# Windowed attention with values as the stationary operand: two head pairs per 32-row strip, row sums by a constant matrix, no transposes before the projection

**Trace summary.** How to read it: one execution, slowest core, us unless ns; L and a number is a source line. 1 busy time by engine, 2 the same in 40 slices (tenths; PEclk the granted TensorE clock), 3 DMA queues, 4 the chain that set the end, 5 groups by cost and what they waited for, 6 DMA issues and landing times. The chain is left out here.

```text
span 1820.3 us, 53510 instructions
## 1 busy us (share of the span) xinstructions
PE 1474.0 (81%) x21475; PEld 930.1 (51%) x21475; DVE 991.4 (54%) x1379; ACT 772.1 (42%) x1039; POOL 376.5 (21%) x243
## 2 busy tenths in 40 slices
PE   1598888888898888597846998988898988977876
PEld 0266655556566666332324665665665666653332
DVE  7444434434444443499974444444444444418998
ACT  1344434434444443354423444444444444434443
POOL 3101111111111110256530111111111111004656
PEclk9996656555555655599975555565555565558999
DMA  5454435444444542022336544454444454400111
GB/s 203 129 128 121 128 98 127 108 108 107 108 116 119 128 119 73 1 69 99 109 112 160 122 111 113 122 125 114 111 113 111 123 127 116 108 19 13 58 46 69
DMA packets 169169, 190.78 MB, mean 105 GB/s; under 512 B 30208, under 2 KB 145280, under 8 KB 167936
## 3 DMA queue, kind: packets, MB, share of 16 engines
q1 hardware_dynamic: 168960, 187.58, 38.8%
HBM read 118.29 MB, written 67.11 MB: 102 GB/s over the span
## 5 line engine op out<-in xcount | busy, mean ns | idle before, releaser
L671 DVE TENSOR_REDUCE m_all<-ps 128x16 f32<-128x1024 f32 x256 | 312.2, 1220 | 371.8 <-PE ps L876 371.8
L910 PE MATMUL ps<-v_ext,work 128*64 128x18 f32 x8192 | 446.9, 262 | 60.2 <-ACT work L462 60.1
L910 PEld LDWEIGHTS ps<-v_ext,work 128*64 128x64 f32 x8192 | 419.1, 207 | 108.9 <-ACT work L462 72.2
L462 ACT ACTIVATE work<-ps,ws 128x1024 f32<-128x1024 f32 x256 | 284.4, 1111 | 303.7 <-PE ps L892 302.2
L382 POOL TENSOR_TENSOR g_lo<-work,g_hi 128x512 f16<-128x512 f32 x64 | 73.8, 1153 | 1145.8 <-ACT g_hi L507 1145.8
L838 PE MATMUL ps<-work,c_hi 128*128 128x512 f16 x384 | 151.2, 394 | 68.3 <-DVE work L758 68.2
L876 PE MATMUL ps<-k_bd,q_pl 48*64 48x128 f16 x4096 | 151.3, 289 | 18.4 <-DMA q_pl<-stack_scratch 11.1
L876 PEld LDWEIGHTS ps<-k_bd,q_pl 48*64 48x64 f16 x4096 | 94.5, 144 | 136.9 <-issue 133.5
L698 DVE BATCH_NORM_STATS2 st<-img (+1 forms) x64 | 44.4, 693 | 212.4 <-POOL img L387 212.4
L758 DVE TENSOR_TENSOR work<-work 128x640 f16<-128x640 f32 x128 | 152.5, 1195 | 5.7 <-ACT work L546 5.5
L546 ACT CAST work<-work 128x640 f16<-128x640 f32 x128 | 91.8, 719 | 145.5 <-DVE work L754 98.2
(11 more groups left out here) (122 smaller groups left out, 1939.7 us busy)
## 6 DMA issues: line engine op xcount, KB each, us to landing
stack_scratch<-work SPq DMA_DIRECT2D x128, 256.0 KB, 2.0
k_bd<-stack_scratch SPq DMA_DIRECT2D x256, 96.0 KB
q_pl<-stack_scratch SPq DMA_DIRECT2D x128, 192.0 KB, 3.7
q_bd<-stack_scratch SPq DMA_DIRECT2D x256, 96.0 KB
k_pl<-stack_scratch SPq DMA_DIRECT2D x128, 192.0 KB, 5.2
stack_scratch<-work SPq DMA_DIRECT2D x128, 128.0 KB, 2.0
out_dram<-work SPq DMA_DIRECT2D x32, 512.0 KB, 2.7
img<-in_x_dram SPq DMA_DIRECT2D x8, 1024.0 KB, 12.7
```

What stands on the lines that cost most here:

```text
L462: a.activation(probs[:, p % 2, :], ps[:, ST_B:ST_B + 2, :].rearrange("p w t -> p (w t)"), ACT.Exp, scale=ws[:, R_EXP:R_EXP + 1]).then_inc( ...
L671: v.tensor_reduce(m_all[:, 0, :, p], ps[:, S_B:S_B + 2, :].rearrange("p r (a k) -> p (r a) k", k=WIN), AX.X, ALU.max).then_inc(max_done, 1)
L910: mm = t_.matmul(ps[64 * w:64 * w + 64, PV_B + p // 2, col:col + VC], probs[:, p % 2, at:at + WIN], v_ext[:, md % BUFS, 2 * p + w, hp, :], ...
```

**Timings so far.**

| what | value |
|---|---|
| median of three executions | 1819.74 us |
| the profiled execution, its own time | 1822.06 us |
| its span in the trace | 1820.3 us |
| TensorE busy, matmul | 1474.0 us, 81% of the span |
| TensorE busy, weight load | 930.1 us, 51% |
| VectorE busy | 991.4 us, 54% |
| ScalarE busy | 772.1 us, 42% |
| GpSimd busy | 376.5 us, 21% |
| granted TensorE clock, mean | 0.67 of full |

**Reference program.**

```python
g = clip((x * ac_w + ac_b) * x, 0.0, 6.0)          # x is group-normed
qkv = einsum('bchw,dc->bdhw', g, qkv_w)            # 384 rows: q, k, v
# -> windows of 8x8, 16 heads of 8
attn = softmax(einsum('wnqd,wnkd->wnqk', q, k) * 8 ** -0.5)
o = einsum('wnqk,wnkd->wnqd', attn, v)
out = einsum('bchw,dc->bdhw', o, proj_w) + proj_b
x = x + out
x = x + conv3x3(group_norm(x), conv_w) + conv_b
```

**Modification.** V becomes the stationary operand. Its tile gets a layout of 32 columns per head, zero outside the eight columns that the head pair and key half fill, so that one 128-row by 32-column stationary block gives a strip of 32 output rows; two head pairs (j = 0, 1) are accumulated into a strip, and four strips lie side by side. The exponentials are the moving operand, 64 columns at a time. The row sums come from a constant `adds` of ones in the same places, as matmuls that move 128 columns over the same exponentials. The result is already channels by tokens: the transposes and their copy fall away. The quotient is now made as scaled = numerator x guess and near = sum x guess, with guess = exp(-ln(sum)) on ScalarE, and (near - 2) x scaled on GpSimd; the sign is taken back by R_RES in the residual. The ScalarE copies of V move behind the copies for the gate.

```diff
--- before.py
+++ after.py
@@ -30,7 +30,8 @@
 ROWS = HJ * HD * PARTS
 HROWS = HD * PARTS
 HP = HEADS // 2
-VC = 2 * HD + 2
+VC = 4 * HD
+HALF = 256
 BUFS = 3
 TWO = 2
 TURN = 6
@@ -71,7 +72,7 @@
         k_pl = sb("k_pl", [P, TWO, HG, UT], F16)
         q_bd = sb("q_bd", [P, TWO, HG, HJ, UT], F16)
 
-        v_ext = sb("v_ext", [P, BUFS, UW, HP, VC])
+        v_ext = sb("v_ext", [P, BUFS, UW, HP // HJ, HJ, VC])
 
         g_hi = sb("g_hi", [P, BUFS, UT], F16)
         g_lo = sb("g_lo", [P, BUFS, UT], F16)
@@ -80,6 +81,7 @@
         pw = sb("pw", [P, P])
         c_hi = sb("c_hi", [P, MATS, P], F16)
         c_lo = sb("c_lo", [P, MATS, P], F16)
+        adds = sb("adds", [P, HJ, VC])
         ident = sb("ident", [P, P])
         share = sb("share", [P, P])
         vecs = sb("vecs", [P, 4])
@@ -101,10 +103,11 @@
         g32 = part(1024, 512)
         qk = part(1536, 1024).bitcast(F16).rearrange("p (s t) -> p s t", s=4)
         probs = part(2560, 2 * 1024).rearrange("p (s t) -> p s t", s=2)
-        rec = [part(4608 + 32 * h, 32).rearrange("p (a e) -> p a e", e=2) for h in range(2)]
-        o_n = [part(4672 + 256 * h, 256) for h in range(2)]
-        o_t = part(5184, 512)
-        res = part(5696, 512)
+        guess = [part(4608 + HALF * h, HALF) for h in range(2)]
+        o_n = part(5120, 512)
+        res = part(5632, 512)
+        scaled = [part(6420 + HALF * h, HALF) for h in range(2)]
+        near = [part(6932 + HALF * h, HALF) for h in range(2)]
 
         cx = part(0, HALO * WIDE).rearrange("p (r c) -> p r c", r=HALO)
         plane = [part(1300 + i * 640, 640).rearrange("p (r c) -> p r c", r=HALO) for i in range(PLANES)]
@@ -147,8 +150,8 @@
         mt_done = sem("mt_done"); m_hi_done = sem("m_hi_done"); m_lo_done = sem("m_lo_done")
         m_in = sem("m_in", 64)
         st_done = sem("st_done", 4); exp_done = sem("exp_done", 4); pv_done = sem("pv_done", 4)
-        rec_done = sem("rec_done", 2); o_done = sem("o_done", 2)
-        ot_done = sem("ot_done", 2); ot_out = sem("ot_out")
+        ln_done = sem("ln_done", 2); guess_done = sem("guess_done", 2)
+        scaled_out = sem("scaled_out", 2); near_out = sem("near_out", 2); less_done = sem("less_done", 2); o_done = sem("o_done", 2)
         proj_done = sem("proj_done"); res_done = sem("res_done"); x1_done = sem("x1_done")
         bn_done = sem("bn_done")
 
@@ -234,7 +237,11 @@
         def v_heads(e):
 
             rows = slice(64 * e, 64 * e + 64)
-            return ps[rows, GA, :].rearrange("p (a d) -> p a d", d=HD)
+            return ps[rows, GA, :].rearrange("p (a j d) -> p a j d", j=HJ, d=HD)
+
+        def v_columns(e, buf):
+
+            return v_ext[64 * e:64 * e + 64, buf, :, :, :, HD * e:HD * e + HD].rearrange("p w a j d -> p (w a) j d")
 
         A_SLOPE, A_OFF, A_MEAN, C_SLOPE, C_OFF = 0, 1, 2, 3, 4
 
@@ -365,26 +372,42 @@
             pool.wait_ge(pool_set, 9)
             g.memset(k_pl[:, :, :, :], -PAIR_MAX).then_inc(pool_set, 1)
             pool.wait_ge(pool_set, 10)
-            g.memset(v_ext[:, :, :, :, :], 0.0).then_inc(pool_set, 1)
+            g.memset(v_ext[:, :, :, :, :, :], 0.0).then_inc(pool_set, 1)
             pool.wait_ge(pool_set, 11)
-            ve = v_ext[:, :, :, :, :].rearrange("p m w h v -> p (m w h) v")
-            g.memset(ve[0:64, :, 2 * HD:2 * HD + 1], 1.0).then_inc(pool_set, 1)
+            g.memset(adds[:, :, :], 0.0).then_inc(pool_set, 1)
             pool.wait_ge(pool_set, 12)
-            g.memset(ve[64:P, :, 2 * HD + 1:VC], 1.0).then_inc(pool_set, 1)
-            pool.wait_ge(pool_set, 13)
+            for j in range(HJ):
+                for c in range(2):
+                    at = 2 * HD * j + HD * c
+                    g.memset(adds[64 * c:64 * c + 64, j, at:at + HD], 1.0).then_inc(pool_set, 1)
+                    pool.wait_ge(pool_set, 13 + 2 * j + c)
 
             for b in range(BATCH):
                 def one(i, m, on):
                     n = i + b * UNITS
 
+                    def quotient(d, h):
+
+                        after(pool, scaled_out, d, h + 1)
+                        after(pool, near_out, d, h + 1)
+                        after(pool, proj_done, d - 1)
+                        settle(pool)
+                        g.tensor_scalar(near[h], near[h], -2.0, None, ALU.add).then_inc(less_done, 1)
+                        after(pool, less_done, d, h + 1)
+                        settle(pool)
+                        g.tensor_tensor(o_n[:, HALF * h:HALF * h + HALF], near[h], scaled[h], ALU.mult).then_inc(o_done, 1)
                     if "H" in on:
                         after(pool, g_hi_done, n + 3)
                         g.tensor_tensor(g_lo[:, m % BUFS, :], g32, g_hi[:, m % BUFS, :], ALU.subtract).then_inc(g_lo_done, 1)
+                    if "E" in on:
+                        quotient(n - 1, 0)
                     if "R" in on:
                         row, col = pixels(i - 2)
                         here = img[:, bass.ds(row, WS), bass.ds(col, UCOL)]
                         after(pool, res_done, n - 2)
                         g.tensor_tensor(here, here, res.rearrange("p (r c) -> p r c", r=WS), ALU.add).then_inc(x1_done, 1)
+                    if "E" in on:
+                        quotient(n - 1, 1)
                 def last_unit():
                     residual(CUNITS - 1, b * CUNITS - 1, 1, kept[1])
                 iterations(pool, b, one, late=last_unit if b else None)
@@ -462,11 +485,14 @@
                         a.activation(probs[:, p % 2, :], ps[:, ST_B:ST_B + 2, :].rearrange("p w t -> p (w t)"), ACT.Exp,
                                      scale=ws[:, R_EXP:R_EXP + 1]).then_inc(exp_done, 1)
 
-                    def turned(d):
-
-                        after(act, ot_done, d)
-                        after(act, proj_done, d - 1)
-                        a.copy(o_t, ps[:, GA, :]).then_inc(ot_out, 1)
+                    def guesses(d, h):
+
+                        after(act, pv_done, d, 2 * h + 2)
+                        after(act, scaled_out, d - 1, h + 1)
+                        after(act, near_out, d - 1, h + 1)
+                        a.activation(guess[h], ps[:, PV_B + h, HALF:2 * HALF], ACT.Ln).then_inc(ln_done, 1)
+                        after(act, ln_done, d, h + 1)
+                        a.activation(guess[h], guess[h], ACT.Exp, scale=-1.0).then_inc(guess_done, 1)
 
                     if "D" in on:
                         after(act, mt_done, n)
@@ -487,26 +513,16 @@
                         after(act, x1_done, n - 3)
                         a.activation(res.rearrange("p (y n x) -> p n y x", y=WS, n=UW),
                                      ps[:, GB, :].rearrange("p (n y x) -> p n y x", y=WS, n=UW), ACT.Identity,
-                                     scale=ws[:, R_QKV:R_QKV + 1], bias=vecs[:, 2:3]).then_inc(res_done, 1)
+                                     scale=ws[:, R_RES:R_RES + 1], bias=vecs[:, 2:3]).then_inc(res_done, 1)
                     if "E" in on:
+                        guesses(n - 1, 0)
                         exps(n - 1, 3)
-                    if "B" in on:
-                        mb = (m + 2) % BUFS
-                        if peeled(i, -2) and b == 0:
-                            act.wait_ge(pool_set, 13)
-                        after(act, v_done, n + 2)
-                        after(act, pv_done, n + 2 - BUFS)
-                        for e in range(2):
-                            a.copy(v_ext[64 * e:64 * e + 64, mb, :, :, HD * e:HD * e + HD].rearrange("p w h d -> p (w h) d"),
-                                   v_heads(e)).then_inc(v_out, 1)
                     if "H" in on:
                         after(act, g32_done, n + 3)
                         after(act, v_done, n)
                         if peeled(i, -2) and b:
                             after(act, cadd_done, b * CUNITS - 1)
                         a.copy(g_hi[:, m % BUFS, :], g32).then_inc(g_hi_done, 1)
-                    if "D" in on:
-                        exps(n, 0)
                     if "G" in on:
                         row, col = pixels(i + 4)
                         if peeled(i, -4):
@@ -515,10 +531,20 @@
                         after(act, gpre_done, n + 3)
                         a.activation(aff.rearrange("p (r c) -> p r c", r=WS), img[:, bass.ds(row, WS), bass.ds(col, UCOL)],
                                      ACT.Identity, scale=cf[:, A_SLOPE:A_SLOPE + 1], bias=cf[:, A_OFF:A_OFF + 1]).then_inc(aff_done, 1)
+                    if "B" in on:
+                        mb = (m + 2) % BUFS
+                        if peeled(i, -2) and b == 0:
+                            act.wait_ge(pool_set, 11)
+                        after(act, v_done, n + 2)
+                        after(act, pv_done, n + 2 - BUFS)
+                        for e in range(2):
+                            a.copy(v_columns(e, mb), v_heads(e)).then_inc(v_out, 1)
+                    if "D" in on:
+                        exps(n, 0)
```

(81 more changed lines are left out.)

**Forecast.** It took TensorE, nearly gapless at half clock in the attention, as the bound: units of 21.4 us become about 20.2, mixing 17.2 (full clock) and 22.9 (half); 1.2 us times 64 saves about 75 us, giving 1745 us, range 1640 to 1900.

**After the run.** Run time went down by 1.6%.

The kernel after takes 1791.68 us (median of four, 1788.13 to 1795.36); the ratio to the kernel before is 0.984 (95% interval 0.982 to 0.987). It is 28 us faster, 1.6%, a small change that is clear of the interval. The prediction had been 75 us.

What follows compares the result with a forecast made beforehand.

Steps and rivals of the forecast that it cites:

- The time of a unit before: Attention of the kernel before: a unit takes about 21.4 us, and there are 64 of them.
- The time of a unit after: Attention of the kernel after: 17.2 us a unit at full clock, 22.9 at half, a mixture of about 20.2.
- The transposes would save 2.1 us a unit: Removed transposes on TensorE: 76.0 us busy plus 61.5 us waiting for V copies, 137 us or 2.1 us a unit.
- A weighing block costs the same at equal clock: Weighing on TensorE: old block 1.9 us; new, with strips side by side, 1.7 us at half clock, 0.85 at full.
- The added wait: Maxima's transpose waits for the second quotient, 2.9 us after last transposed scores; with first guess, 1.5 us more a unit.
- The clock would rise for a part of each unit: TensorE dense for some 10 us from maxima's transpose to projection, with full clock expected for part of it.

**Why the prediction was right and where it failed.**

**Main cause of the outcome.** The change holds two large opposite parts. In the old weighing 64-column weight loads stood behind every 18 moved columns (TensorE's weight loads busy 1.96 of 2.00 us in such a stretch); the new one moves 64 and 128 columns behind loads of 32, and the granted clock of TensorE in the attention rises with it. With the new weighing alone, and the transposes, the division and the order of before, the kernel took 1595.9 us against 1819.8, at an attention clock of 0.87 against 0.60. That the clock is the cause is shown by the old weighing with 64 columns moved in place of 18: the same instructions in the same order, more work, no block shorter at equal clock (1.97 us against 1.90 at half, 1.15 against 1.11 at full), and 1607.9 us at a clock of 0.84. The rest of the change costs 196 us of these 224. Of that, 134 us are one wait: the transpose of the maxima writes a bank that the second quotient is still read from, and so stands behind an exponential, a logarithm, an exponential and two products. With the maxima in a free bank the kernel took 1657.9 us against 1791.7. With the logarithm and exponential of the sums left out besides, it took 1617.5 us. The last 22 us are not clear of the noise.

**The time of a unit before: this step failed.** The prediction took 21.4 us a unit for the kernel before and put 20.2 us for the kernel after, so 1.2 us times 64 was its 75 us. The starts of the maxima's transposes, one a unit, give the true pace, 31 units from first to last (each line has the first and the last start in us, before and then after, for the first and the second image):

```profile
L986 PE MATMUL ps<-ident,m_all x32: 417/474/477, 73.8 to 719.4; 128*128 128x128 f32 x32
...
L986 PE MATMUL ps<-ident,m_all x32: 417/474/477, 969.3 to 1603.5; 128*128 128x128 f32 x32
...
L1009 PE MATMUL ps<-ident,m_all x32: 444/470/472, 76.0 to 692.9; 128*128 128x128 f32 x32
...
L1009 PE MATMUL ps<-ident,m_all x32: 444/470/472, 946.7 to 1573.7; 128*128 128x128 f32 x32
```

Before, that is 20.8 and 20.5 us; after, 19.9 and 20.2 us. The old unit had been put 0.6 to 0.9 us too long. The true difference, about 0.6 us, times 64 is 37 us; the stretches outside of these starts grew by 9 us, and the rest is the gain. Where the 21.4 comes from can be seen in the trace of before: the unit from 388.80 to 410.33 us ran at 0.50 from end to end and took 21.5 us, and the two behind it, each with a stretch at 1.00 (mean 0.58), took 20.5.

**The time of a unit after: near, by luck.** The prediction added 1.5 us for the waits, which gave 22.9 us at half clock, and then took 2.7 us off for the clock, to a mixture of 20.2 that it had nothing to size by. The runs have 3.5 us a unit for the clock (224 us by 64, with the new weighing alone) and 3.1 us for the rest of the change (196 us by 64), from a unit of 20.6. A start that was too long, a wait that was too cheap and a clock that gave too little came to 20.2 together, where the trace has 19.9 and 20.2. That the time would stay within 2% of before, as it did, had been given a chance of 0.04.

**The transposes would save 2.1 us a unit: wrong.** Their busy time and their wait for the V copies were added up as if both left the time; the final difference of 1.2 us doesn't have the 2.1 as a term that can be followed. With the transposes alone left out of the kernel before, it took 1831.9 us against 1819.8, no faster: the weighing's wait for the exponential grew from 60 to 160 us. They filled a wait on ScalarE that has to be sat out anyway.

**A weighing block costs the same at equal clock: right.** The prediction had 1.9 us for the old block and, at half and full clock, 1.7 and 0.85 us for the new one. At half clock from its first start to the scores behind it, it took 1.83 us before (412.59 to 414.42) and 1.86 us after (416.59 to 418.45). Four strips do run side by side: at full clock the block of 24 matmuls took 1.03 us (405.35 to 406.38), and the old one 1.05 (423.13 to 424.18 in the trace of before). A single f32 matmul of 512 columns, that of the projection, took 1.05 us from its start to the next block (401.64 to 402.69); my estimate from it is that the block's 2,048 columns (16 matmuls of 64, 8 of 128), one after another, would take about four times that. The Trainium skill, "TensorE: Matmul & The Clock Gate", Part 3 on packing small matmuls, has column tiles run concurrently, with 2.38 times for three; this trace agrees, with about four for four.

**The added wait: right in place and length, too cheap in the sum.** The prediction put the maxima's transpose 2.9 us after the last transposed scores, and 7.9 us after the weighing that frees the V buffer. The trace has 3.0 us (411.34 to 414.34) and 7.9 us (406.4 to 414.34). But the prediction put 1.5 us a unit for all that the waits add. This wait alone was worth 2.1 us (134 us by 64, with the maxima in a free bank), and the logarithm and exponential of the sums 0.6 more (40 us by 64).

**The clock would rise for a part of each unit: right.** In the attention it went from 0.60 to 0.75 (100 to 700 us of the trace). In the unit shown, TensorE worked for 0.98, 1.22 and 0.88 of 2 us from 404 to 410 us and the clock fell to 0.50 at about 409.5, ahead of the 3.0 us pause before the maxima's transpose (411.34 to 414.34). It stayed there through the pause and for some 5 us of work behind it, and was back at 1.00 from 420 us. The Trainium skill, "TensorE: Matmul & The Clock Gate", Part 1, says that throttled is the default and activity releases it, and this trace agrees: the clock fell after a stretch in which TensorE was idle for more than half of the time and rose in dense work. The Trainium skill's advice on the same page, under "Why this matters for your kernels", to keep TensorE busy has to be read with care here. The kernel before shows TensorE busy for 2.00 of 2.00 us at a clock of 0.50, with blocks made of 18-column matmuls behind 64-column weight loads, and the same blocks with 64 columns moved brought 0.84.

**The place of the V copies** was not priced by the prediction. Put back ahead of the gate's two operations in the new kernel, with both of these ahead of the exponential, they cost 123 us (1914.5 against 1791.7). What their new place is worth against the order of before was not measured.

**What to carry to other kernels.**

Read the granted clock of a stretch beside the busy share: a busy TensorE at 0.50 is not at its limit, and a block that mostly loads weights may be worth reshaping even if it gets no shorter at equal clock. Take the pace of a pipeline from the first and last start of one instruction, not from one unit picked out of the trace. Before counting a removed block as a gain, ask which wait it filled; and when a bank is read by a slower chain than before, look for what else is written to that bank.

**What the runs showed of the hardware that I had not expected.**

- Moving 64 columns in place of 18 behind the same weight loads made the kernel 11.8% faster (1607.9 against 1822.7 us in that comparison), with the clock of the attention at 0.84 in place of 0.60. At half clock the block went from 1.90 to 1.97 us, at full clock from 1.11 to 1.15: most of the time of the added columns is hidden behind the weight loads.
- On GpSimd, the addition of a constant to 256 columns took 0.85 us and the product of two tiles of 256 columns 0.73 us: the operation with one tile was the slower one. TensorE waited for the product only 8.9 us in all, ahead of the projection.
